# Joining the conditional copies of a 16-entry table decode: four instructions a chunk instead of seven

### Which function is being tuned?

```python
def _ghost_linear(x, idx, lut):          # lut: 16 floats, idx: int32 in 0..15
    w = lut[idx]
    return jnp.einsum('bsh,oh->bso', x, w)
...
gate = _ghost_linear(x, gate_idx, lut)   # gate_idx, up_idx: (688, 256), down_idx: (256, 688)
up = _ghost_linear(x, up_idx, lut)
h = jax.nn.silu(gate) * up
return _ghost_linear(h, down_idx, lut)
...
x = x + _L0_attn_ref(xn, ...) + _L0_ffn_ref(xn, ...)    # x: (16, 256, 256)
xn = _layernorm(x, axis=-1)
x = x + _L1_attn_ref(xn, ...) + _L1_ffn_ref(xn, ...)    # mixture of 8 experts, top 2, and a shared one
```

### Which lines change?

Copies that test the same bit and are independent are done by one instruction over two planes: (0,2) from (1,3) and (4,6) from (5,7) on bit 1, (0,4) from (2,6) on bit 2, and 0 from 4 on bit 3. The mask is broadcast over the two planes. A joined copy waits for all four planes. Odd chunks place plane v in slot 8 - v, so ScalarE writes the planes of chunks 1 to 3 in the order 0, 7, 5, 1, 3, 2, 6, 4 at the places in its list where the planes stood before. In VectorE's list a joined copy stands where the later of its parts stood. The bit planes wait for the last copy that read the same bit in the chunk before.

```diff
-SELECTS = ((0, 1, 1), (2, 3, 1), (4, 5, 1), (0, 2, 2), (6, 7, 1), (4, 6, 2), (0, 4, 3))
-SELECT_AFTER = (0, 0, 0, 2, 0, 5, 6)
+SELECTS = (((0, 2), (1, 3), 1), ((4, 6), (5, 7), 1), ((0, 4), (2, 6), 2), ((0,), (4,), 3))
+SELECT_AFTER = (0, 0, 2, 3)
...
     "act": """
-        VALUE:1:0 VALUE:1:1 VALUE:1:2 VALUE:1:3 VALUE:1:4 X:1 VALUE:1:5 V:0 WHI:0 VALUE:1:6 VALUE:1:7 VALUE:2:0
+        VALUE:1:0 VALUE:1:7 VALUE:1:5 VALUE:1:1 VALUE:1:3 X:1 VALUE:1:2 V:0 WHI:0 VALUE:1:6 VALUE:1:4 VALUE:2:0
...
-        PV:0:2 G:0:2 VALUE:3:1 VALUE:3:2 VALUE:3:3 H:0:2 G:0:3 NM:1:0 VALUE:3:4 G:1:0 PV:0:3 VALUE:3:5 VALUE:3:6
-        G:1:1 V:1 H:0:3 H:1:0 VALUE:3:7 HI:dn1_0 ST:1:0 NM:1:1 G:1:2 ST:1:1 ST:1:2 H:1:1 WHI:3 ST:1:3 PV:1:0 OT:0
+        PV:0:2 G:0:2 VALUE:3:7 VALUE:3:5 VALUE:3:1 H:0:2 G:0:3 NM:1:0 VALUE:3:3 G:1:0 PV:0:3 VALUE:3:2 VALUE:3:6
+        G:1:1 V:1 H:0:3 H:1:0 VALUE:3:4 HI:dn1_0 ST:1:0 NM:1:1 G:1:2 ST:1:1 ST:1:2 H:1:1 WHI:3 ST:1:3 PV:1:0 OT:0
...
     "dve": """
-        BIT:0:0 DIFF BIT:0:1 BIT:0:2 LNS:0 BIT:0:3 LNS:1 LNN:0 SELECT:0:0 SELECT:0:1 LO:qk0 X:0 BIT:1:0 SELECT:0:2
-        SELECT:0:3 SELECT:0:4 SELECT:0:5 QK:0 SELECT:0:6 LO:v0 BIT:1:1 LNN:1 SELECT:1:0 SELECT:1:1 X:1 BIT:1:2
-        BIT:1:3 SELECT:1:2 BIT:2:0 SELECT:1:3 MAX:0:0 MAX:0:1 MAX:0:2 SELECT:1:4 SELECT:1:5 MAX:0:3 SELECT:1:6
-        MAX:0:4 MAX:0:5 MAX:0:6 MAX:0:7 BIT:2:1 SELECT:2:0 BIT:2:2 BIT:2:3 SELECT:2:1 SELECT:2:2 QK:1 SELECT:2:3
-        SELECT:2:4 BIT:3:0 SELECT:2:5 SELECT:2:6 BIT:3:1 LO:wo0 G:0:0 G:0:1 MAX:1:0 MAX:1:1 G:0:2 MAX:1:2 MAX:1:3
-        SELECT:3:0 SELECT:3:1 G:0:3 BIT:3:2 BIT:3:3 MAX:1:4 MAX:1:5 SELECT:3:2 G:1:0 SELECT:3:3 MAX:1:6 MAX:1:7
-        SELECT:3:4 G:1:1 SELECT:3:5 SELECT:3:6 TR:0 YP:0 G:1:2 OT:0 G:1:3 LO:qkv1 G:0:4 G:0:5 YP:1 YA:0 YF:0 LNS:2
+        BIT:0:0 DIFF BIT:0:1 BIT:0:2 LNS:0 BIT:0:3 LNS:1 LNN:0  SELECT:0:0 LO:qk0 X:0 BIT:1:0 
+         SELECT:0:1 SELECT:0:2 QK:0 SELECT:0:3 LO:v0 BIT:1:1 LNN:1  SELECT:1:0 X:1 BIT:1:2
+        BIT:1:3  BIT:2:0  MAX:0:0 MAX:0:1 MAX:0:2 SELECT:1:1 SELECT:1:2 MAX:0:3 SELECT:1:3
+        MAX:0:4 MAX:0:5 MAX:0:6 MAX:0:7 BIT:2:1  BIT:2:2 BIT:2:3 SELECT:2:0  QK:1 
+        SELECT:2:1 BIT:3:0 SELECT:2:2 SELECT:2:3 BIT:3:1 LO:wo0 G:0:0 G:0:1 MAX:1:0 MAX:1:1 G:0:2 MAX:1:2 MAX:1:3
+         SELECT:3:0 G:0:3 BIT:3:2 BIT:3:3 MAX:1:4 MAX:1:5  G:1:0  MAX:1:6 MAX:1:7
+        SELECT:3:1 G:1:1 SELECT:3:2 SELECT:3:3 TR:0 YP:0 G:1:2 OT:0 G:1:3 LO:qkv1 G:0:4 G:0:5 YP:1 YA:0 YF:0 LNS:2
...
+        def slot(c, v):
+            return PAIRS - v if c % 2 else v
+
         def value_of(c, v):
-            return values[:, (PAIRS if c % 2 else 0) if v == 0 else v, 0:WIDTH[c]]
+            return values[:, slot(c, v), 0:WIDTH[c]]
+
+        def values_of(c, vs):
+            at = sorted(slot(c, v) for v in vs)
+            return values[:, at[0]:at[-1] + 1:at[-1] - at[0] or 1, 0:WIDTH[c]]
+
+        def leaf_before(c, v):
+            return slot(c - 1, slot(c, v))
...
-                    elif r:
-                        act.wait_ge(select_done, len(SELECTS) * (r - 1) + LAST_READ[j])
+                    elif j and r:
+                        act.wait_ge(select_done, len(SELECTS) * (r - 1) + LAST_READ[leaf_before(r, j)])
...
-                    else:
-                        wait(dve, select_done, len(SELECTS) * r)
+                    elif r:
+                        dve.wait_ge(select_done, len(SELECTS) * (r - 1) + BIT_LAST_READ[j])
...
-                    dve.wait_ge(value_done, PAIRS * r + other + 1)
+                    dve.wait_ge(value_done, max(VALUE_NTH[r, v] for v in kept + other) + 1)
...
-                    dve.copy_predicated(value_of(r, kept), bit_of(r, bit), value_of(r, other)).then_inc(select_done, 1)
+                    chosen = bit_of(r, bit).unsqueeze(1).broadcast_to([P, len(kept), WIDTH[r]])
+                    dve.copy_predicated(values_of(r, kept), chosen, values_of(r, other)).then_inc(select_done, 1)
```

More of the change, by code:

```diff
@@ L97 @@
 UNIT_KINDS = ("X", "NM", "QK", "TR", "V", "VR", "OT", "CT", "MAX", "ST", "PROJ")
-LAST_READ = {other: n + 1 for n, (_, other, _) in enumerate(SELECTS)}
+LAST_READ = {other: n + 1 for n, (_, others, _) in enumerate(SELECTS) for other in others}
+BIT_LAST_READ = {bit: n + 1 for n, (_, _, bit) in enumerate(SELECTS)}
 WARM_PRODUCTS = 8
@@ L138 @@
         VALUE:0:0 VALUE:0:1 VALUE:0:2 VALUE:0:3 HI:qk0 VALUE:0:4 X:0 VALUE:0:5 VALUE:0:6 VALUE:0:7 HI:v0 QK:0
-        VALUE:1:0 VALUE:1:1 VALUE:1:2 VALUE:1:3 VALUE:1:4 X:1 VALUE:1:5 V:0 WHI:0 VALUE:1:6 VALUE:1:7 VALUE:2:0
-        VALUE:2:1 VALUE:2:2 VALUE:2:3 WHI:1 HI:wo0 VALUE:2:4 NM:0:0 NM:0:1 VALUE:2:5 G:0:0 VALUE:2:6 QK:1 ST:0:0
-        VALUE:2:7 G:0:1 ST:0:1 ST:0:2 ST:0:3 PV:0:0 ST:0:4 ST:0:5 WHI:2 PV:0:1 ST:0:6 ST:0:7 H:0:0 VALUE:3:0 H:0:1
-        PV:0:2 G:0:2 VALUE:3:1 VALUE:3:2 VALUE:3:3 H:0:2 G:0:3 NM:1:0 VALUE:3:4 G:1:0 PV:0:3 VALUE:3:5 VALUE:3:6
-        G:1:1 V:1 H:0:3 H:1:0 VALUE:3:7 HI:dn1_0 ST:1:0 NM:1:1 G:1:2 ST:1:1 ST:1:2 H:1:1 WHI:3 ST:1:3 PV:1:0 OT:0
+        VALUE:1:0 VALUE:1:7 VALUE:1:5 VALUE:1:1 VALUE:1:3 X:1 VALUE:1:2 V:0 WHI:0 VALUE:1:6 VALUE:1:4 VALUE:2:0
+        VALUE:2:7 VALUE:2:5 VALUE:2:1 WHI:1 HI:wo0 VALUE:2:3 NM:0:0 NM:0:1 VALUE:2:2 G:0:0 VALUE:2:6 QK:1 ST:0:0
+        VALUE:2:4 G:0:1 ST:0:1 ST:0:2 ST:0:3 PV:0:0 ST:0:4 ST:0:5 WHI:2 PV:0:1 ST:0:6 ST:0:7 H:0:0 VALUE:3:0 H:0:1
+        PV:0:2 G:0:2 VALUE:3:7 VALUE:3:5 VALUE:3:1 H:0:2 G:0:3 NM:1:0 VALUE:3:3 G:1:0 PV:0:3 VALUE:3:2 VALUE:3:6
+        G:1:1 V:1 H:0:3 H:1:0 VALUE:3:4 HI:dn1_0 ST:1:0 NM:1:1 G:1:2 ST:1:1 ST:1:2 H:1:1 WHI:3 ST:1:3 PV:1:0 OT:0
         HI:qkv1 G:1:3 HI:dn1_1 PV:1:1 ST:1:4 H:1:2 ST:1:5 H:1:3 G:0:4 G:0:5 PV:1:2 H:0:4 ST:1:6 H:0:5 HI:gu1_0
@@ L223 @@
 CHUNK_LO_NTH = {e: order_of(e, "WLO") for e in ("dve", "pool")}
+VALUE_NTH = order_of("act", "VALUE")
+VALUE_FIRST = {c: min((n, j) for (r, j), n in VALUE_NTH.items() if r == c)[1] for c in range(N_CHUNKS)}
 HI_NTH = {e: order_of(e, "HI") for e in ("act", "pool")}
@@ L762, in _ @@
                 elif kind == "VALUE":
-                    if j == 0:
+                    if j == VALUE_FIRST[r]:
                         act.wait_ge(diff_done, 1)
                         act.wait_ge(bits_done, BITS * r + 1)
-                        if r >= 2:
-                            chunk_ready(act, r - 2)
-                    elif r:
-                        act.wait_ge(select_done, len(SELECTS) * (r - 1) + LAST_READ[j])
+                    if j == 0 and r >= 2:
+                        chunk_ready(act, r - 2)
+                    elif j and r:
+                        act.wait_ge(select_done, len(SELECTS) * (r - 1) + LAST_READ[leaf_before(r, j)])
                     act.activation(value_of(r, j), bit_of(r, 0), ACT.Identity, scale=lutd[:, j:j + 1],
```

### Where does the old version spend its time?

How to read it: one execution, slowest core, us unless ns; L and a number is a source line. 1 busy time by engine, 2 the same in 40 slices (tenths; PEclk the granted TensorE clock), 3 DMA queues, 4 the chain that set the end, 5 groups by cost and what they waited for, 6 DMA issues and landing times.

```text
span 217.4 us, 4572 instructions; the slowest of 8 cores (212.2 to 217.4 us)
## 1 busy us (share of the span) xinstructions
PE 188.7 (87%) x1700; PEld 163.4 (75%) x1700; DVE 157.6 (72%) x309; ACT 129.9 (60%) x222; POOL 94.2 (43%) x96
## 2 busy tenths in 40 slices
PE   2266478869999989998999998899999999999993
PEld 1255466557578967887998777888878988889993
DVE  2879998984979999746589866887277755445663
ACT  3787988296999866972626723275463534562420
POOL 5300041400063143868668694584864073625320
PEclk9997589979999999999999999999999999999999
DMA  4960456700565301199700565401661412300011
GB/s 120 200 244 0 71 90 105 120 18 4 89 108 88 105 5 51 17 289 308 312 0 3 85 178 104 123 0 25 148 110 17 76 29 74 121 0 3 0 48 48
DMA packets 10900, 19.22 MB, mean 88 GB/s; under 512 B 2608, under 2 KB 4224, under 8 KB 10880
## 3 DMA queue, kind: packets, MB, share of 16 engines
q1 hardware_dynamic: 10880, 18.94, 36.4%
HBM read 12.04 MB, written 0.54 MB: 58 GB/s over the span
## 4 chain that ended last, share of the span: by engine, by line
PE 54%; SPq 13%; DVE 12%; DMA 7%; issue 5%; ACT 5%; DVEq 0%; ACTq 0%
SPq L483 12%; PE gu L566 6%; PE gu L567 5%; PE gu L568 5%; DMA rawB<-w_lin 4%; PE acc L566 4%; PE pv L673 4%; PE acc L568 3%; PE acc L567 3%; DMA rawA<-w_lin 3%; PE paira L647 2%; PE pairb L647 2%; DVE values L867 2%; PE pairb L566 2%; PE pairb L568 2%
## 5 line engine op out<-in xcount | busy, mean ns | idle before, releaser
L867 DVE COPY_PREDICATED values<-bits,values 128x1024 f32<-128x1024 uint16 (+1 forms) x28 | 38.7, 1406 | 1.6 <-ACT values L771 0.8
L566 PE MATMUL gu<-xT,wG 128*128 128x256 f32 x112 | 32.8, 293 | 0.4 <-DVE hb L1005 0.4
L567 PE MATMUL gu<-xT,wG 128*128 128x256 f32 x112 | 31.5, 282 | 0.0
L568 PE MATMUL gu<-xT,wG 128*128 128x256 f32 x112 | 31.5, 281 | 0.0
L1039 POOL TENSOR_TENSOR hs<-hb,hs 128x256 fp32r<-128x256 f32 (+1 forms) x18 | 17.4, 971 | 29.1 <-ACT hs L843 29.0
L834 ACT ACTIVATE th<-gu 128x256 f32<-128x256 f32 (+1 forms) x40 | 15.3, 383 | 20.5 <-PE gu L568 20.3
L843 ACT CAST hs<-hb 128x256 fp32r<-128x256 f32 (+1 forms) x40 | 16.0, 408 | 17.6 <-POOL hb L1067 12.2
L1067 POOL TENSOR_TENSOR hb<-hb,combB 128x256 f32<-128x256 f32 x22 | 16.5, 756 | 22.6 <-DVE hb L1005 20.8
L998 DVE SCALAR_TENSOR_TENSOR th<-th,gu 128x256 f32<-128x256 f32 (+1 forms) x40 | 16.6, 414 | 11.2 <-ACT th L834 11.2
L1026 POOL TENSOR_TENSOR wA<-values,wA 128x1024 fp32r<-128x1024 f32 (+1 forms) x3 | 7.4, 2453 | 38.0 <-ACT wA L776 37.1
L566 PEld LDWEIGHTS gu<-xT,wG 128*128 128x128 f32 x112 | 21.1, 188 | 1.3 <-DVE hb L1005 0.8
(11 more groups left out here) (198 smaller groups left out, 559.1 us busy)
## 6 DMA issues: line engine op xcount, KB each, us to landing
stk<-split SPq DMA_DIRECT2D x96, 64.0 KB, 2.3
rawG<-w_lin SPq DMA_DIRECT2D x7, 512.0 KB, 9.9
rawA<-w_lin SPq DMA_DIRECT2D x8, 256.0 KB, 4.0
combB<-comb_kept SPq DMA_DIRECT2D x4, 512.0 KB, 4.0
rawQ<-w_lin SPq DMA_DIRECT2D x1, 776.0 KB, 8.5
idx<-idx SPq DMA_DIRECT2D x3, 256.0 KB, 8.0
xt<-x_in SPq DMA_DIRECT2D x2, 256.0 KB, 4.6
rawB<-w_lin SPq DMA_DIRECT2D x1, 512.0 KB, 8.4
```

The costliest lines, as they stand in the source:

```text
L566: pe.matmul(out, lhs(0), rhs(0), start=start, stop=False, **more)
L567: pe.matmul(out, lhs(0), rhs(1), start=False, stop=False, **more)
L568: return pe.matmul(out, lhs(1), rhs(0), start=False, stop=stop, **more)
L867: dve.copy_predicated(value_of(r, kept), bit_of(r, bit), value_of(r, other)).then_inc(select_done, 1)
```

### What were the times without the change?

| | |
|---|---|
| time, median of 3 runs (lowest to highest) | 217.98 us (216.98 to 218.91) |
| the profiled execution's own time; span of its slowest core | 219.35 us; 217.4 us |
| spans of the 8 cores | 212.2 to 217.4 us |
| busy: TensorE, VectorE, ScalarE, GpSimd | 188.7, 157.6, 129.9, 94.2 us |
| TensorE busy in 0 to 22, 22 to 45, 45 to 65, 65 to 90 us | 9.49, 15.89, 18.52, 24.00 us |
| VectorE busy in the same stretches | 15.10, 22.26, 14.89, 23.20 us |
| chain that ended last, by engine | TensorE 54%, transfer issues 13%, VectorE 12%, transfers 7% |

### What was expected?

The prediction took VectorE's in-order queue in the first 90 us as the bound: 1.5 + 3 + 4 = 8.5 us late, less about 1.5 us of cheaper joins and some slack, gave 6.5 over 217.98, so 224.5 us, range 220.5 to 229.

### Faster or slower?

The edit cost 9.0% of the run time.

| | before | after |
|---|---|---|
| time in the comparison | 218.42 us (216.98 to 218.95) | 237.48 to 238.48 us |
| ratio, 95% interval | | 1.090 [1.0853, 1.0947] |
| spans of the 8 cores; their median | 212.2 to 217.4; 214.4 us | 229.1 to 235.9; 231.8 us |
| VectorE's copies, busy on the slowest core | 38.7 us in 28 | 37.0 us in 16 |
| TensorE busy for the same 1700 matmuls | 188.7 us | 196.3 us |

Two or more cores of a die ran at a granted clock near 0.83 in most executions of the changed kernel, which then took 248 to 251 us (median of all 249.23); the comparison leaves these out.

The account below looks back on a forecast made before the run.

Parts of the forecast that it names:

- Joining saves 0 to 0.18 us each, at most 2.2 us.: VectorE's copies: time goes with columns, which joining leaves unchanged, so 0 to 0.18 us a join, at most 2.2 for twelve.
- about 1.5 us of cheaper joins and some slack: Amount taken off the 8.5 us of late starts, leaving 6.5 us over 217.98.
- The query-key split moves by about 1.5 us.: Chunk 0: joined copies wait for plane 7 until 17.7 us and end at 22.4; the split behind moves about 1.5 us.
- Three us more at the transpose of batch 1, behind the first copy of chunk 1.: Chunk 1: first copy waits for ScalarE's sixth plane, about 29.5 us instead of 24.68; the transpose's low half waits; 3 us.
- Four us more at the gate product of chunk 3.: Chunk 3: joined copy waits for the sixth plane, near 72.2 us; the gate product releasing TensorE's next tile queues behind; 4 us.
- The sum of three places is the loss.: Late starts in chunks 0, 1 and 3 add up: 1.5 + 3 + 4 = 8.5 us late, before the deduction.
- TensorE has little idle time to absorb this.: After 45 us TensorE has little idle time to absorb the late starts; no separate size given.
- The rival, a gain of 2.2 us from a saturated VectorE.: Each join saves 0.18 us, late starts stay hidden, VectorE's saturated stretch loses 2.2 us: 216 us; chance of faster 0.06.

### Why the direction was right and the size wrong by a factor of three

The main cause of the 19.6 us (ratio 1.090 [1.0853, 1.0947]) is that VectorE's copies start later, for two reasons, and that VectorE and TensorE work strictly in order, so that the delay passes to all that stands behind. Lateness below is the median start over the eight cores against the kernel before.

- **Later planes, about 11 us.** A joined copy waits for four planes, and with the reversed slots ScalarE writes them in an order in which the first copy of chunks 1 to 3 needs the sixth. VectorE's idle time until a plane was written rose from 0.8 to 12.6 us. With the natural order of planes put back in chunk 3 alone, and nothing else changed, the wait there fell from 5.2 to 1.2 us, TensorE's from 4.1 to 0.2, and the time from 1.090 to 1.060 of the kernel before, some 6.6 us. In that chunk the new order was not even needed, as ScalarE stood idle ahead of no plane with either. The other 5 us are the difference to the plain copies below. How they divide between the wait for four planes, the order in chunks 1 and 2, and the clock, was not run apart.
- **Later places, about 8 us.** A joined copy stands where the later of its two parts stood. With no joined copy at all, seven plain copies a chunk, the slots, planes and waits of the kernel before, but with the copies moved to those places, the kernel took 227.06 us, 1.0375 [1.0322, 1.0429]. With the move in the last two chunks only it took 222.58 us, 1.0193 [1.0164, 1.0223]. With joined copies in the last two chunks only, and the natural order of planes everywhere, it took 225.06 us, 1.0271 [1.0197, 1.0345], though its copies waited only 1.8 us for planes; the intervals of these two overlap. The shares of 11 and 8 us hold for taking the places first; the two effects were not shown to be independent.
- **Not the joined form.** With every joined copy issued as two plain ones at the same places and behind the same waits the kernel took 238.69 us, 1.093 [1.0861, 1.1004]. Reading two planes at once through a step, with a broadcast mask, costs nothing that can be seen.

Point by point:

- *Joining saves 0 to 0.18 us each, at most 2.2 us.* The low end. With twelve joins the copies took 37.0 us of VectorE where the plain copies at the same places took 37.4: 0.03 us a join. The sum took off "about 1.5 us of cheaper joins and some slack" and went from 8.5 to 6.5 us; the joins gave 0.4 us and no slack showed. The Trainium skill, "Vector Engine (DVE) Microarchitecture Reference", section "Measured stream behaviour on trn2", gives some 75 ns as the fixed cost of an instruction after overlap, which by itself would make an estimate of 0.9 us for twelve; the rows here show 0.4 and the measurement decides. Either is far below the loss.
- *The query-key split moves by about 1.5 us.* Right: 2.0 us in the median of the cores, behind a wait of 2.4 us for the last plane.
- *Three us more at the transpose of batch 1, behind the first copy of chunk 1.* Right: 3.0 us (from 2.0 to 5.0 us late).
- *Four us more at the gate product of chunk 3.* A little low: 5.2 us (from 8.5 us late at the gate eviction before it to 13.7).
- *The sum of three places is the loss.* This is the step that failed. The three places measured 2.0 + 3.0 + 5.2 = 10.2 us. The forecast read the late start of a copy in chunks 0, 1 and 3 and left out what lies between, and it had no term for a copy that stands later in the list without waiting, which by itself costs the 8 us above. From the transpose to the third gate eviction another 3.5 us came up: 1.6 to the end of chunk 1, where ScalarE waited 3.5 us for the last copy (1.3 before), 1.6 in chunk 2, and 0.3 behind it. In chunk 2 ScalarE waited 1.7 us for a slot that a late copy of chunk 1 still held, VectorE waited 1.4 and 0.6 us for planes, and the early copy no longer filled VectorE's gap. From the gate product to the reciprocal of batch 0 it was 3.0 us: more copy work stood behind the last row maxima (plain copies at the same places lose 1.9 us there), and TensorE ran at its lower clock, as said next. Then 0.7 us to the median span, 17.4 in all; the slowest cores differ by 1 to 2 us more.
- *TensorE has little idle time to absorb this.* Right in that the delay passed through, but it also did more than that. After the new wait of 4.1 us the granted clock was 0.52 over 5 us, the lower of its two levels (1.2 of 2.4 GHz), with starts 0.21 us apart where they had been 0.12. With products in that wait whose results nobody uses, the same 24 matmuls started 0.12 us apart and the stretch was 1.6 us shorter in the median, though the total, 236.20 us, 1.079 [1.0697, 1.0880], is not clearly apart from the changed kernel's. The Trainium skill, "TensorE: Matmul & The Clock Gate", section "What's actually happening", says that idle time throttles the array to 1.2 GHz and activity releases it; the trace agrees, with 0.52 behind the wait and 1.00 when it was filled. On the slowest core the same 1700 matmuls were busy for 196.3 us against 188.7, and 188.9 us in the kernel at 222.58 us; how much of this lies on the path that sets the end was not isolated. It is not most of the loss: a core of the changed kernel with a mean granted clock of 0.970 had a span of 229.5 us, where the slowest core before had 217.4 us at 0.967.
- *The rival, a gain of 2.2 us from a saturated VectorE.* It fell with the size of the saving. VectorE was saturated in the stretch of chunk 3, 23.2 of 25 us, but by work that joining doesn't shorten.

Putting other work ahead of three blocked copies gave back as much as the plane order in chunk 3 (230.78 us, 1.056 [1.0475, 1.0647]). By the starts it came from chunk 3 alone: the query-key split was 3 us earlier, but the first row maximum 2.1 us later, and the copies still had to be done before the next stage.

### What carries over to other kernels?

Before two instructions are merged into one, ask when the last operand of the merged one is written, and what stands behind it in its queue; then ask what idle time the earlier of the two had been filling. Read the price of the merge itself from two neighbouring rows: where two in a row take 2.51 us and the merged one takes 2.47, nothing is to be gained, and any wait that it adds is a loss. When a delay is added up over a schedule, go through every stage from the first late start to the last, and take the lateness of one stage as the start of the next, rather than add the few places where a wait is seen.

### What was not expected of the hardware?

- Reading the copy's operands through a step between planes and a mask broadcast over two planes costs no more than plain operands: 2.47 us for 2 x 1024 columns, 2.99 for 2 x 1248, where two plain copies in a row took 2.51 and 3.04.
- The granted clock made equal waits cost unequal amounts on the cores. Behind a wait for the same gate product of 4.10 us (core 1) and 4.29 us (core 5) the first kept the 0.21 us spacing for the 24 matmuls and the second for 15.
- Forty products with unused results, 2.94 us of TensorE in a gap of about 4 us, kept it at the higher level for the work behind: a granted clock of 1.00 there, in place of 0.52, and starts 0.12 us apart in place of 0.21.
